# The last attention block: scores of the first four heads computed in two halves of the keys, with the value projection behind them

## What was changed

For heads 0 to 3 the product over 512 keys becomes three products over 256: one for keys 0 to 255 from `kT3` as soon as that half is there, and two that add up in PSUM for keys 256 to 511, one from each of the two unsummed parts `kab3[:, 1, 0]` and `kab3[:, 1, 1]`. The addition to `kT3` stays, since all later products use it. The two value products move from ahead of these scores to behind them, five products of zeros are left out, ScalarE's load of the exponential's table goes ahead of the copies of the values, and the PSUM banks of keys and values are assigned otherwise.

```diff
--- before.py
+++ after.py
@@ -255,7 +255,7 @@
         VALUE3 = (5, 5, 5, 1)
         TOKEN3, OT3_BANK = 0, 3
 
-        Q3_BANK, K3_BANK, V3_BANK, TABLE_BANK, BIAS3_BANK = 2, ((6, 3), (0, 1)), 7, (0, 4), 5
+        Q3_BANK, K3_BANK, V3_BANK, TABLE_BANK, BIAS3_BANK = 2, ((0, 1), (6, 7)), 5, (0, 4), 5
 
 
         QH_BANK = (2, 3, 6, 7)
@@ -722,18 +722,11 @@
             norm_turn(4, 1)
             l3_all_keys(0)
             l3_all_keys(1)
-            values(3, 0)
-            values(3, 1)
-            keep_warm(5, 2)
 
             def l3_scores(h):
 
                 claim(eng, h % G3, "max3", h + 1)
-                if h < G3:
-                    eng.wait_ge(sem("kT3"), G)
-                    eng.wait_ge(sem("qm3"), G3)
-                else:
-                    eng.wait_ge(sem("max3"), h - G3 + 1)
+                eng.wait_ge(sem("max3"), h - G3 + 1)
 
             def l3_score(h, kt=None):
 
@@ -806,12 +799,31 @@
                         mm(bank(k).rearrange("p (a q) -> p a q", q=P), zeros[rows, :],
                            zeros[rows, :].unsqueeze(1).to_broadcast([LANE, 4, P]))
 
-            l3_first(range(0, 4))
-            keep_warm(4, 3)
-            for k in range(5, 8):
+            def l3_first_by_halves():
+
+                eng.wait_ge(sem("qm3"), 1)
+                eng.wait_ge(sem("kT3"), 1)
+                for h in range(G3):
+                    claim(eng, h, "max3", h + 1)
+                    mm(bank(h)[:, half(0)], qm3[lane(h), 0, :], kT3[lane(h), half(0)], True, False)
+                for v in range(2):
+                    eng.wait_ge(sem("rope_t3"), 4 + v)
+                    for h in range(G3):
+                        last = mm(bank(h)[:, half(1)], qm3[lane(h), 0, :], kab3[lane(h), 1, v, :], False, v == 1)
+                        if v:
+                            last.then_inc(sem("s3_mm"), 1)
+
+            l3_first_by_halves()
+            values(3, 0)
+            values(3, 1)
+            for k in (4, 6, 7):
                 keep_warm(k, 0)
+            eng.wait_ge(sem("kT3"), G)
+            eng.wait_ge(sem("qm3"), G3)
             for h in range(4, 7):
                 l3_first((h,))
+                if h == 6:
+                    eng.wait_ge(sem("vv"), 2 * G)
                 zeros_beside(((h + 2) % G3, (h + 3) % G3), (4 + (h + 2) % G3, 4 + (h + 3) % G3))
             eng.wait_ge(sem("consts3"), 3)
             l3_turn_max(0)
@@ -1035,11 +1047,9 @@
             eng.wait_ge(sem("lane3"), 1)
             for e in range(G3):
                 act.activation(qm3[:, e, :], q3[:, :], ACT.Copy, scale=lane3[:, e:e + 1]).then_inc(sem("qm3"), 1)
+            act.activation(table[:, 0:1], ones[:, 0:1], ACT.Exp)
             values_evac(3, 0)
             values_evac(3, 1)
-
-
-            act.activation(table[:, 0:1], ones[:, 0:1], ACT.Exp)
 
             def l3_mT(e):
                 eng.wait_ge(sem("m3_tr"), e + 1)
```

## The computation

```python
def _rope(x):
    ...
    x0, x1 = (x[..., 0::2], x[..., 1::2])
    o0 = x0 * cos - x1 * sin
    o1 = x1 * cos + x0 * sin
    return jnp.stack([o0, o1], axis=-1).reshape(x.shape)

def _mha(x, w_qkv, b_qkv, w_ao, b_ao, n_head):
    B, T, C = x.shape
    hd = C // n_head
    qkv = x @ w_qkv + b_qkv
    q, k, v = jnp.split(qkv, 3, axis=-1)
    q = _rope(q.reshape(B, T, n_head, hd)).transpose(0, 2, 1, 3)
    k = _rope(k.reshape(B, T, n_head, hd)).transpose(0, 2, 1, 3)
    v = v.reshape(B, T, n_head, hd).transpose(0, 2, 1, 3)
    attn = jnp.einsum('bhqd,bhkd->bhqk', q, k) * (1.0 / np.sqrt(hd))
    attn = jax.nn.softmax(attn, axis=-1)
    out = jnp.einsum('bhqk,bhkd->bhqd', attn, v)
    ...

h = _rmsnorm(x, g1) * (1.0 + scale1[:, None, :]) + shift1[:, None, :]
x = x + _mha(h, w_qkv, b_qkv, w_ao, b_ao, n_head)
h = _rmsnorm(x, g2) * (1.0 + scale2[:, None, :]) + shift2[:, None, :]
x = x + _ffn(h, w_fc, b_fc, w_fo, b_fo)
```

## Baseline

| | us |
|---|---|
| median of 3 runs | 130.03 |
| lowest, highest | 129.64, 134.65 |
| profiled execution, its own time | 131.04 |
| span of its slowest core | 129.3 |
| spans of the 8 cores | 127.0 to 129.3 |
| PE busy | 119.4 (92%) |
| DVE busy | 89.2 (69%) |
| ACT busy | 66.2 (51%) |
| POOL busy | 38.3 (30%) |

### Its profile

How to read it: one execution, slowest core, us unless ns; L and a number is a source line. 1 busy time by engine, 2 the same in 40 slices (tenths; PEclk the granted TensorE clock), 3 DMA queues, 4 the chain that set the end, 5 groups by cost and what they waited for, 6 DMA issues and landing times.

```text
span 129.3 us, 2726 instructions; the slowest of 8 cores (127.0 to 129.3 us)
## 1 busy us (share of the span) xinstructions
PE 119.4 (92%) x1002; PEld 85.6 (66%) x1002; DVE 89.2 (69%) x245; ACT 66.2 (51%) x140; POOL 38.3 (30%) x77
## 2 busy tenths in 40 slices
PE   6799999999889979999998999899899999997892
PEld 2126887999566626767897578479766368884381
DVE  0268789998798999957787798761666998404322
ACT  4205604729398367866563493066147227885150
POOL 1044016890224589902532200250221111100110
DMA  2989999910000000000000000000000000000000
GB/s 69 235 196 345 300 265 329 342 71 0 0 3 5 0 0 0 0 0 5 0 3 0 3 5 0 0 0 0 0 5 0 0 0 5 0 5 0 5 0 20
DMA packets 2536, 7.15 MB, mean 55 GB/s; under 512 B 236, under 2 KB 1500, under 8 KB 2268
## 3 DMA queue, kind: packets, MB, share of 16 engines
q1 hardware_dynamic: 2380, 6.72, 17.8%
q10 hardware_dynamic: 144, 0.27, 0.7%
HBM read 6.92 MB, written 0.07 MB: 54 GB/s over the span
## 4 chain that ended last, share of the span: by engine, by line
PE 78%; DVE 8%; ACT 4%; DMA 4%; issue 3%; POOL 1%; POOLq 0%; ACTq 0%; DVEq 0%
PE pp L302 66%; DMA wf_sb<-wf 4%; PE pp L587 3%; PE pp L476 2%; PE pp L381 2%; DVE early L1236 2%; DVE window L1236 2%; DVE xn L1242 1%; POOL rstd L1077 1%; ACT window L1052 1%; ACT early L946 1%; PE pp L607 1%; PE pp L522 1%; DVE squares L1469 1%; PE pp L673 1%
## 5 line engine op out<-in xcount | busy, mean ns | idle before, releaser
L302 PE MATMUL pp<-zeros 128*128 128x512 bf16 (+1 forms) x81 | 21.1, 406 | 1.5 <-POOL zeros L1079 1.0
L1077 POOL TENSOR_TENSOR rstd<-var,mhalf 128x2 f32<-128x2 f32 (+1 forms) x11 | 7.7, 703 | 45.9 <-DVE var L1242 45.9
L869 ACT ACTIVATE hT<-pp,shf,scl 128x256 f32<-128x256 f32 (+1 forms) x11 | 6.1, 553 | 17.4 <-PE pp L476 17.4
L302 PEld LDWEIGHTS pp<-zeros 128*128 128x128 bf16 (+1 forms) x81 | 7.3, 103 | 8.4 <-issue 3.1
L1666 DVE TENSOR_REDUCE nm<-pp 128x1 f32<-128x512 f32 x16 | 10.0, 685 | 2.5 <-PE pp L302 2.5
L302 PE MATMUL pp<-hT,w_sb 128*128 128x256 f32 (+1 forms) x48 | 10.7, 356 | 0.1
L1052 ACT ACTIVATE window<-pp 128x512 f32<-128x512 f32 x16 | 8.5, 599 | 3.3 <-PE pp L302 3.2
L302 PE MATMUL pp<-kT,early 32*128 32x128 f32 (+1 forms) x74 | 9.9, 371 | 0.1
L935 ACT ACTIVATE gT<-pp,w_sb 128x256 f32<-128x256 f32 x16 | 7.2, 474 | 4.1 <-PE pp L302 4.1
L302 PEld LDWEIGHTS pp<-hT,w_sb 128*128 128x128 f32 x48 | 7.3, 191 | 1.7 <-ACT hT L869 1.1
L302 PE MATMUL pp<-early,qT 128*128 128x512 f32 x16 | 7.7, 602 | 0.7 <-ACT early L946 0.7
(11 more groups left out here) (243 smaller groups left out, 269.3 us busy)
## 6 DMA issues: line engine op xcount, KB each, us to landing
wm_sb<-wm SPq DMA_DIRECT2D x1, 1290.0 KB, 10.6
w_sb<-w SPq DMA_DIRECT2D x1, 1078.5 KB, 17.3
rw_sb<-rows SPq DMA_DIRECT2D x1, 832.0 KB, 14.3
w_sb<-w SPq DMA_DIRECT2D x1, 790.5 KB, 15.0
early<-adj SPq DMA_DIRECT2D x2, 384.0 KB
w_sb<-w SPq DMA_DIRECT2D x1, 706.0 KB, 18.6
w_sb<-w SPq DMA_DIRECT2D x1, 311.0 KB, 5.2
xT<-xt ACTq DMA_DIRECT2D x1, 266.0 KB, 4.8
```

The lines of the kernel that those rows point to most:

```text
L302: return pe.matmul(o, l, r, start=start, stop=stop)
L869: return act.activation(o, i, ACT.Identity, bias=bias, scale=scale)
L1077: return pool.tensor_tensor(o, a, b, op)
```

## A guess before measuring

The prediction took a serial chain to bound the kernel: second key half scaled and summed, TensorE's scores, then VectorE's maxima. An earlier first maximum less the values' cost, 0.75 - 0.05 = 0.7 us, took 130.03 to 129.3 us, range 128.7 to 130.1.

## Timing with the edit

Run time went down by 1.1%.

The changed kernel takes 128.52 us (median of four runs, 128.45 to 128.73) against 129.93 us before; the ratio is 0.9885, with a 95% interval of 0.9851 to 0.9919. So it is faster by about 1.15%, or 1.0 to 1.9 us, about twice the 0.7 us that were forecast, and the time lies just under the range of 128.7 to 130.1. One of the four runs before, at 134.65 us, was a slow one; the median of the other three is 129.83 us.

A forecast was written before the change was run, and what follows sets the result against it.

The forecast's parts named there:

- TensorE's start on the second key half was the limit: Scores of heads 0 to 3: starting the first half early brings VectorE's first maximum near 99.6 instead of 100.34, 0.75 us earlier.
- the values behind the scores would cost up to 0.1 us: Values between the first four heads and head 4: head 4 starts near 100.95, delaying its maximum by at most 0.1 us.
- the gain reaches the end one to one: From the first maximum to the kernel's end: TensorE is the chain afterwards, so nearly all of the gain reaches the end.
- these two terms: Whole kernel: 0.75 us from the earlier first maximum, less 0.05 us for the values behind the scores, gives 0.7 us.
- the kernel before takes 130.03 us: Whole kernel: the starting time from which the forecast subtracted its gain of 0.7 us.
- The way to the other side: TensorE's queue: eight extra products crowd it, values delay heads 4 to 6 by about 1 us; 0.5 us net loss, 130.5 us.

## Afterwards

### Why the prediction missed

The main cause of the measured outcome is the one that was forecast, and a second one, unforeseen and half as large, came on top. Of the 1.23 us that the traces show from VectorE's last pair of key products (the two on the second half of the keys) to the last addition of the kernel (29.34 to 28.11 us on six of eight cores), 0.81 us are the earlier first maximum of the scores, and 0.29 us are a pause of TensorE that the kernel before had at one place of its instruction stream and the changed one has not; the last 0.12 us were lost on those six cores some 3.5 us ahead of that pause.

- **That TensorE's start on the second key half was the limit, and the first maximum would move by 0.75 us: right, slightly low.** It came 1.75 us behind the start of the last pair instead of 2.56. With the scores computed whole but everything else changed it stayed at 2.56 us and the kernel at a ratio of 1.0004, so the new order alone gives none of this. Halves with the second half taken from the summed keys gave 0.45 us (2.11), the unsummed parts 0.36 us more.
- **That the values behind the scores would cost up to 0.1 us, taken as 0.05: too much.** The values were expected to hold head 4's scores back to 1.35 us behind the first maximum. These started 1.03 us behind it (99.03 against 98.00; 1.02 before), and the seven maxima ran 4.28 us without a gap, as before. The forecast also saw the move as a price only. It is a condition: with the values put back ahead, the first maximum came at 2.42 us and only 0.14 of the 0.81 us were left, since TensorE reached the first half 0.63 us later.
- **That the gain reaches the end one to one: right for this part.** The distance from the first maximum to the copy of the last turned maxima is 12.38 us before and after, and from VectorE's last copy of the turned values to the last addition it is 8.86 us in both.
- **That the gain is these two terms and no more, 0.75 - 0.05 = 0.7 us: this is the step that failed.** The sum had no term for what a different number of TensorE instructions does to code that nobody edited. In the kernel before, one weight load of the last 32 products of the attention (exponentials with values) went out alone, and TensorE stood still behind it, at a price of 0.29 us, with its data ready. With three products of zeros of the kernel before cut into thirteen, which makes its stream 20 instructions longer and leaves the rest alike, that pause was gone, the 0.12 us ahead of it too, and the path went from 29.34 to 28.92 us (ratio 0.9968, interval 0.9945 to 0.9992). In the changed kernel with the second half taken from the summed keys, two products of zeros fewer gave the last products the old place in the stream: the pause came back on six of eight cores, 28.47 to 28.77 us, and the 0.12 us did not. In the changed kernel with whole scores, whose stream is 12 instructions shorter than before, it came about six products later.
- **That the kernel before takes 130.03 us: 0.2 us too high.** The sum started from the median of three runs, one of which took 134.65 us; the median of 35 later runs is 129.85 us. From there the same gain of 0.7 us gives 129.15 us.
- **The way to the other side, that extra products and late values would crowd TensorE and cost 0.5 us, did not occur.** TensorE was through the pieces of the first key half in 0.71 us, nearly all of it while VectorE still scaled the second; the eight products on the unsummed parts took 1.07 us for all four heads, from 96.94 to 98.01, and the first maximum began at 98.00.

The parts add up to 0.81 + 0.29 + 0.12 = 1.22 us, which makes 129.85 - 1.22 = 128.6 us; 128.52 us were measured. What is left, 0.1 us, is within the intervals.

What the pause is stays open. The Trainium skill, on the page "Runtime: NRT & Kernel Launch", section "Instruction fetch mechanics", says that each engine's instructions are streamed in by DMA in blocks of 16 KiB, and that crossing a block's end is mostly hidden. By that, the trace agrees on the size: the page of the profile before has 8 transfers of kind "instruction" in queue q8 for 0.13 MB, 16 KB each. Whether the pause is the end of such a block was not shown. On core 2 of the kernel before, no such transfer was under way in the pause, which ends at 116.99 us: one started at 113.24 and the next at 121.36. But the pause goes with their timing where the same kernel has it on some cores only: with the second half summed and two products of zeros fewer, the last transfer started 23.1 us behind the last pair of key products on the six cores with the pause, and at 19.7 and 19.5 us on the two without. That is not the whole of it either, for with whole scores it started 23.2 to 24.0 us behind on all eight cores, and two of them had no pause. What was shown is that the pause depends on the place in the stream, and that it cost 0.29 us on the path. The cause of the 0.12 us ahead of it stays open as well: they went when the stream of the kernel before was made 20 instructions longer, and did not return with the old place.

### What to carry to other kernels

When a reduction waits for a matmul whose operand is a sum made elsewhere, the matmul can start on the finished half and take the unsummed parts as products that add up in PSUM; that saved 0.81 us here, but only once the work that did not feed the reduction had been moved out from between. When two long instruction streams are compared at the level of a few tenths of a microsecond, line up the whole path from the edit to the end core by core: a length change of the TensorE stream alone was worth up to 0.42 us. A wait named "issue" behind a single weight load whose data was ready is the row to look for, and a control with the old schedule and the new length tells it from the edit.

### What was unexpected of the hardware

- A pause of TensorE tied to the place in its stream: 1.71 against 1.42 us for the same 32 products and the copy behind them. It was on eight of eight cores in the kernel before and on six of eight in each of two variants, and on none of the 24 cores of the three kernels whose stream is 20 instructions longer than before. The granted clock was 1.0 in the pause (116 to 120 us of core 2 before).
- Where it falls inside a dense row of products, part of it is hidden: 0.21 instead of 0.29 us when it came six products later.
- Two products of 256 columns for each head, from the unsummed parts, on four groups of 32 rows side by side took 1.07 us for all four heads, in 16 records of the trace; one product of 512 columns for each took 1.14 to 1.47 us in 8 records.
